# Retention and gated feed-forward block: ScalarE scales the second tile's input, and the second tile's queries and scores move behind the weights' sums

### What does this kernel compute?

```python
def _L0_attn_ref(x, Wq, bq, Wk, bk, Wv):
    q = jnp.einsum('bsh,oh->bso', x, Wq) + bq
    k = jnp.einsum('bsh,oh->bso', x, Wk) + bk
    v = jnp.einsum('bsh,oh->bso', x, Wv)
    D = decay_mask(seq_len, GAMMA, x.dtype)          # GAMMA**(i-j) for i >= j, else 0
    scores = jnp.einsum('bqh,bkh->bqk', q, k) * D[None]
    return jnp.einsum('bqk,bkh->bqh', scores, v)

def _L0_ffn_ref(x, w1_w, w1_s, w2_w, w2_s, h1_w, h1_s, h2_w, h2_s, w3_w, w3_s):
    h = silu(_tlin(x, w1_w, w1_s)) * _tlin(x, w2_w, w2_s)   # _tlin: x @ w.T * s, w in -1, 0, 1
    h = gelu(_tlin(h, h1_w, h1_s), approximate=False)
    h = gelu(_tlin(h, h2_w, h2_s), approximate=False)
    return _tlin(h, w3_w, w3_s)

x = x + _layernorm(_L0_attn_ref(_layernorm(x), ...))
x = x + _layernorm(_L0_ffn_ref(_layernorm(x), ...))
```

### What was edited?

The scaling of the second tile's input (`xs_normed(t1)`) leaves VectorE; VectorE computes the shift instead, and ScalarE scales with scale and bias, two chunks before and two after `first_r(1)`. The third tile's statistics, aggregation, variance and scaled mean stand ahead of, or among, the first tile's attention statistics instead of being spread to the end of its second norm. On TensorE the product for `v` stands before `first_retained(0)`, the second tile's queries stand behind the flag's products, and its scores behind the first tile's first gated layer; the idle products (`keep_warm`) change in number. On ScalarE the order of the copies and sums follows.

```diff
+        second_shift = sem("second_shift")
...
             nc.gpsimd.tensor_tensor(silu_s[:], half_s1[:], scales[:, S_2:S_2 + K], ALU.mult).then_inc(silu_s_done, 1)
-
-            wait(pool, xs_done, count(t1))
             w_rounded(1, range(2))
             half_inverse_root(1, 0)
             half_inverse_root(1, 1)
+            inverse_root((1, 0), 0)
             w_rounded(1, range(2, 4))
             half_inverse_root(2, 0)
             half_inverse_root(2, 1)
             wait(pool, x2_done, count(t0))
-            inverse_root((1, 0), 0)
             w_rounded(2, range(4))
...
+            def second_xs(chunks):
+                act.wait_ge(second_shift, 1)
+                for c in chunks:
+                    last = nc.scalar.activation(xs[1][:, c, 0:P - 1], x_in[1][:, c, 0:P - 1], ACT.Identity,
+                                                bias=norm0[:, 1, c:c + 1], scale=norm0[:, 0, c:c + 1])
+                if CHUNKS - 1 in chunks:
+                    last.then_inc(xs_done, 1)
...
-            first_r(0)
             act.wait_ge(av_ps, 2)
             nc.scalar.activation(v[:], ps_h[0][:, 0:P], ACT.Copy).then_inc(av_done, 1)
+            first_r(0)
+            second_xs((0, 1))
             first_r(1)
+            second_xs((2, 3))
             low_summed(1)
+            low_summed(2)
+            low_summed(3)
             xsT_copied(t1)
-            low_summed(2)
-            y_copied(t1)
-            low_summed(3)
             act.wait_ge(flag_ps, 1)
             nc.scalar.activation(flag[0:1, :], ps_att[0][0:1, 0:1], ACT.Copy).then_inc(flag_done, 1)
+            xs_normed((1, 0), (0, 1))
             first_x2T(0)
+            y_copied(t1)
             first_x2T(1)
+            xs_normed((1, 0), (2, 3))
             act.wait_ge(half_s1_done, 1)
             tanh_half(t0, 0)
             tanh_half(t0, 1)
-            xs_normed((1, 0), (0, 1))
             silu_rounded(t0, 0)
             tanh_half(t0, 2)
-            xs_normed((1, 0), (2, 3))
             silu_rounded(t0, 1)
+            tanh_half(t0, 3)
             r_copied(t1)
-            tanh_half(t0, 3)
             silu_rounded(t0, 2)
...
-            xs_normed(t1)
+            dve.wait_ge(ln_rstd[0], count(t1))
+            nc.vector.scalar_tensor_tensor(norm0[:, 1, :], mean_var[:, 0, :, 0], -1.0, norm0[:, 0, :], mult, mult).then_inc(second_shift, 1)
+            third_stats(range(CHUNKS))
             half_attn_stats(0)
-            third_stats((0,))
+            aggregated((1, 0), 0)
             half_aggregated(1, 0)
             half_variances(1, 0)
             half_attn_stats(1)
-            third_stats((1,))
+            shifted_variances((1, 0), 0)
             half_aggregated(1, 1)
             half_variances(1, 1)
             half_residual(0)
-            third_stats((2,))
             half_x1_stats(0)
             half_residual(1)
             half_aggregated(2, 0)
             half_variances(2, 0)
             half_x1_stats(1)
-            third_stats((3,))
+            xs_scaled_mean((1, 0))
             half_aggregated(2, 1)
             half_variances(2, 1)
             half_x2(0)
-            aggregated((1, 0), 0)
             half_x2(1)
-            shifted_variances((1, 0), 0)
...
             scores_masked(t1)
             state_chain(t1)
-            xs_scaled_mean((1, 0))
             dve.wait_ge(silu_s_done, 1)
...
                 first_x2_transposed(1)
-                keep_warm(ps_att[0], 2)
                 gated_layer(t0, 0)
+                score_blocks(t1)
                 gated_layer(t0, 1, queries_in_bank=False)
                 retained(t1, (0, 1))
...
             first_scores(1)
-            first_retained(0)
             pe.wait_ge(wv_aug_done, 1)
             pe.wait_ge(tri_in, 16)
             nc.tensor.matmul(ps_h[0][:, 0:P], wv_aug[:], table[:, C_CENTRE:C_CENTRE + P], start=True, stop=True).then_inc(av_ps, 1)
+            first_retained(0)
...
             xs_transposed(t1)
             outer_products(t1)
-            keep_warm(ps_att[0], 3)
-            queries(t1)
-            keep_warm(ps_att[0], 6)
-            score_blocks(t1)
+            keep_warm(ps_att[0], 12)
             pe.wait_ge(low_sums_done, len(PIECES))
...
             last.then_inc(flag_ps, 1)

+            queries(t1)
             first_x2_transposed(0)
```

More of the change, by code:

```diff
@@ L787, in x_stats @@
                 variances(tile, 0)
[L789 to L796, removed]
             def state_chain(tile):
```

### What does the profiler show before the change?

One profiled execution on the slowest core, in us unless ns is written; L12 is line 12 of the kernel. 1 busy time (PEld: TensorE's weight loads), 2 busy tenths in 40 slices (PEclk: granted clock), 3 DMA queues, 4 the chain that ended last, 5 costly groups with the idle time before them and its releaser, 6 DMA issues.

```text
span 446.1 us, 8086 instructions
## 1 busy us (share of the span) xinstructions
PE 434.5 (97%) x2272; PEld 362.5 (81%) x2272; DVE 362.4 (81%) x1074; ACT 322.4 (72%) x585; POOL 265.0 (59%) x225
## 2 busy tenths in 40 slices
PE   8899999999999999999999999999999999999993
PEld 8778878888888888888888888888888888888782
DVE  6887978899888889888888988889898887876534
ACT  3675877787777787677778777787876778767862
POOL 3655675466675656767465676746567665444652
PEclk9999999999999999999999999999999999999997
DMA  8200012111121211112131111212111120100011
GB/s 289 102 0 26 1 48 95 48 58 51 49 83 47 94 47 47 47 47 94 47 94 47 47 47 47 94 47 94 47 47 47 47 96 1 48 0 1 1 47 51
DMA packets 25447, 25.38 MB, mean 57 GB/s; under 512 B 3152, under 2 KB 19920, under 8 KB 25168
## 3 DMA queue, kind: packets, MB, share of 16 engines
q1 hardware_dynamic: 24720, 24.63, 16.6%
q10 hardware_dynamic: 704, 0.47, 0.4%
HBM read 16.92 MB, written 4.24 MB: 47 GB/s over the span
## 4 chain that ended last, share of the span: by engine, by line
PE 84%; ACT 4%; DVE 3%; issue 2%; POOL 1%; POOLq 0%; DVEq 0%; ACTq 0%
PE ps_h L1243 47%; PE ps_z L1243 18%; PE ps_att L1204 3%; PE ps_z L1173 3%; PE ps_att L1215 3%; PE ps_att L1193 3%; PE ps_att L1206 2%; PE ps_att L1183 2%; PE ps_att L1154 1%; PE ps_z L1154 1%; ACT ha_hi L572 1%; DVE gate L852 1%; DVE h_a L860 1%; DVE ha_lo L777 1%; ACT tanh_z L566 1%
## 5 line engine op out<-in xcount | busy, mean ns | idle before, releaser
L584 ACT ACTIVATE h_g<-ps_h,scales 128x512 f32<-128x512 f32 x127 | 87.4, 688 | 59.7 <-PE ps_h L1243 59.3
L1243 PE MATMUL ps_h<-ha_hi,w_hi 128*128 128x512 f32 x256 | 102.0, 398 | 0.1
L1243 PE MATMUL ps_h<-hb_hi,w_hi 128*128 128x512 f32 (+1 forms) x256 | 101.7, 398 | 0.0
L1243 PE MATMUL ps_h<-ha_lo,w_hi 128*128 128x512 f32 x256 | 100.2, 392 | 0.6 <-DVE ha_lo L777 0.5
L1243 PE MATMUL ps_h<-hb_lo,w_hi 128*128 128x512 f32 (+1 forms) x256 | 99.4, 389 | 0.0
L379 POOL TENSOR_TENSOR hc_lo<-h_g,hc_hi 128x512 fp32r<-128x512 f32 x47 | 61.4, 1305 | 48.5 <-DVE ha_lo L777 26.2
L379 POOL TENSOR_TENSOR hb_lo<-h_g,hb_hi 128x512 fp32r<-128x512 f32 x48 | 60.9, 1283 | 23.7 <-ACT hb_hi L586 16.0
L373 POOL TENSOR_TENSOR rstd<-var_eps,neg_half 128x4 f32<-128x4 f32 x45 | 45.5, 1011 | 34.9 <-DVE var_eps L774 33.1
L777 DVE TENSOR_TENSOR ha_lo<-h_a,ha_hi 128x512 fp32r<-128x512 f32 x59 | 50.9, 862 | 9.7 <-ACT ha_hi L572 9.0
L566 ACT ACTIVATE tanh_z<-ps_z,half_s 128x512 f32<-128x512 f32 x63 | 43.4, 689 | 19.5 <-PE ps_z L1243 19.5
L1243 PEld LDWEIGHTS ps_h<-ha_lo,w_hi 128*128 128x128 f32 x256 | 48.2, 188 | 11.3 <-DVE ha_lo L777 1.8
(11 more groups left out here) (188 smaller groups left out, 811.0 us busy)
## 6 DMA issues: line engine op xcount, KB each, us to landing
rows_all<-rows SPq DMA_DIRECT2D x12, 512.0 KB, 3.6
x_late<-x SPq DMA_DIRECT2D x15, 256.0 KB, 2.4
out<-result SPq DMA_DIRECT2D x15, 256.0 KB, 2.6
x_in<-in_x SPq DMA_DIRECT2D x14, 256.0 KB, 2.8
xT<-in_xT SPq DMA_DIRECT2D x12, 256.0 KB, 3.0
w_raw<-in_ffn_w SPq DMA_DIRECT2D x2, 1024.0 KB, 9.7
w_raw<-in_ffn_w SPq DMA_DIRECT2D x1, 512.0 KB, 6.5
x_third<-in_x SPq DMA_DIRECT2D x1, 256.0 KB, 6.8
```

The source lines that it names most:

```text
L584: nc.scalar.activation(h_g[m][:], ps_h[m % 2][:], ACT.Gelu, scale=s_m).then_inc(done, 1)
L1243: return nc.tensor.matmul(out, w, half if exact else half.bitcast(F32), start=start, stop=stop)
```

### How long did it take before?

| | |
|---|---|
| median of 3 runs | 448.1 us (447.83 to 448.2) |
| the profiled execution | 448.12 us, span in the trace 446.1 us |
| TensorE busy | 434.5 us (97% of the span) |
| VectorE, ScalarE, GpSimd busy | 362.4, 322.4, 265.0 us |
| chain that ended last, by engine | PE 84%, ACT 4%, DVE 3%, issue 2%, POOL 1% |
| granted TensorE clock, mean | 0.995 of full speed |

### Faster or slower?

The kernel needs nearly the same time, 0.31% more.

The kernel after takes 449.64 us (median of 7 runs, 449.08 to 450.19), the kernel before 448.2 us in the same runs (447.82 to 448.95): a ratio of 1.0031, 95% interval 1.0021 to 1.0041. The change costs about 1.4 us.

A forecast was written before the change was run, and what follows sets the result against it. TensorE limits the steady loop, so only its saturation point (31.81 us before) counts: 21.82 + 0.3 + 1.05 + 1.16 + 0.68 + 0.92 gives 25.9, plus 7.2 about 33.1, 1.3 us later: 449.4 us, between 448.2 and 450.6.

The forecast's parts named there:

- its sum: First gated layer at 21.82 us, terms to first gate at 25.9, then 7.2 us: end near 33.1, 1.3 us later.
- The main cause: VectorE's queue: second tile's mask (0.68 us) and state chain (0.92) precede the first gate and wait for later scores.
- The way to the end: VectorE after the first gate: four rounds of gate and product (4 x 1.46 us), last rounding and low part (0.64 + 0.70).
- VectorE's freed time does not reach the end: Work taken off VectorE brings first tile's x2 forward a few tenths of a microsecond, not expected to reach the end.
- the weights' sums on ScalarE: ScalarE: these sums still gate the branch; second tile's copies leave that queue, but four scalings enter it.
- The stated way to the other side: x2's second half and gated layer over 1.5 us earlier, at 20.3, fewer ScalarE copies: 447.2 us; chance of faster 0.14.
- how much later the first gate starts: VectorE's first gate: 25.9 us after, where mask and state chain ended at 23.57 before; 2.3 us later.
- what the stretch behind the gate absorbs: First gate to last low part: 7.2 us needed, 8.24 before, so about 1.0 us of waiting absorbs part of 2.3.

### Why was the prediction right?

It forecast 449.4 us, 1.2 us more than before (in its sum 1.3), and 449.64 us was measured, 1.4 us more. The cause that it named, mask and state chain waiting for scores that come late, is the one that the runs show. Of the way from there to the end it saw only half, and two sizes in its sum were off and cancelled; that the number came so near is in part luck.

Places are counted below from a point ahead of which both kernels do the same work, ScalarE's second copy of the first tile's `y`, at 8.71 us in the trace before and 9.41 us in the trace after.

- **The main cause, right.** The second tile's score products were moved behind the first tile's first gated layer. VectorE works in order and has the mask and state chain of that second tile ahead of the first gate; after the change it stands idle for 1.78 us waiting for the scores. Counted from the common point, the first gate starts 1.32 us later and VectorE's last low part ends 1.25 us later, and TensorE's long layers follow. With the score products directly ahead of that gated layer instead of directly behind it, nothing else changed, the kernel took 448.42 us instead of 449.64 us; with queries and scores put back where they were, 448.11 us; with their move alone, 450.23 us. The page "TensorE: Matmul & The Clock Gate" of the Trainium skill, in the table at its head, calls VectorE's queue a strict FIFO. The trace agrees: the input of the gate was there at 24.01 us, and the gate ran at 25.82 us, after work that stood ahead of it.
- **The way to the end, seen in half.** The prediction led the delay through VectorE alone: first gate, four rounds, last low part. TensorE waits for the same state chain, 0.79 us, before the second tile's retained products, and then has no wait until the end of the stretch; the chain that ended last goes this way. Before and after:

```profile
23.74 0.43 PE L1204 MATMUL ps_att<-scores,xs 128*128 128x128 f32 x2
...
23.80 0.67 DVE L852 SCALAR_TENSOR_TENSOR gate<-tanh_z,ps_z 128x512 f32<-128x512 f32 x1
```

```profile
26.05 0.46 PE L1202 MATMUL ps_att<-scores,xs 128*128 128x128 f32 x2 [0.79 <-DVE state L805]
...
28.86 0.69 DVE L852 SCALAR_TENSOR_TENSOR gate<-tanh_z,ps_h 128x512 f32<-128x512 f32 x1 [0.20 <-ACT tanh_z L565]
...
30.68 0.69 DVE L852 SCALAR_TENSOR_TENSOR gate<-tanh_z,ps_z 128x512 f32<-128x512 f32 x1 [0.35 <-ACT tanh_z L565]
```

From the common point the retained products start 1.61 us later (16.64 against 15.03 us). VectorE's third and fourth gates stand idle for `tanh`, whose input TensorE delivers, so that an earlier first gate alone would hardly have helped. Nor would earlier retained products alone: TensorE's fourth gated half starts at 28.75 us and needs the second round's product, which VectorE ended at 28.66 us. The two ways lie within 0.1 us of each other, and no run moves one without the other.

- **VectorE's freed time does not reach the end, right, but for another reason.** Scaling the second tile on ScalarE and the early norm of the third tile brought the last half of x2 forward by 0.73 us from the common point, but the queries' product (1.12 us) then stood ahead of x2's transposes on TensorE, and the first gated layer began only 0.24 us earlier. The prediction's reason was the weights' sums on ScalarE, for which the branch waits; in the kernel after they end 0.34 us earlier than before (9.66 against 10.00 us from the common point), and the gated layer waits 1.04 us for ScalarE's copy of x2T, not for the branch. Without the move of queries and scores these parts gave a ratio of 0.9993 (0.9984 to 1.0001): no gain that the runs can tell from none. The stated way to the other side, a gated layer 1.5 us earlier, did not occur.
- **First size off: how much later the first gate starts.** The prediction had 2.3 us; the traces show 1.32 us. It added 0.3 us because the copy of y stands between two evictions of x2T; the gated layer in fact started 0.24 us earlier, which is 0.54 us of the difference. The rest is small: in the kernel before, the gate began 0.23 us behind the state chain's end, from which the prediction counted, since VectorE worked out the third tile's scaled mean in between; and gated layer, scores, mask and chain took 0.2 us less than their sum.
- **Second size off: what the stretch behind the gate absorbs.** The prediction let 1.0 us of waiting in that stretch absorb part of the delay. It absorbed 0.07 us: from the start of the first gate to the end of the last low part it is 8.00 us in the kernel before and 7.93 us in the kernel after, where the prediction's sum had 7.2 us. New waits took the place of the old: the 0.20 and 0.35 us ahead of the third and fourth gates, and 0.91 us ahead of the last low part, where the sum had 0.64 us for ScalarE's rounding. There VectorE waits for GpSimd's low part of the third round, which ends at 33.03 us, 0.21 us behind ScalarE's last rounding; ScalarE's copy of r (30.55 to 31.14 us) stands ahead of the third rounding that GpSimd needs. And TensorE has no room there either: from 26.05 us on its chain has no wait until it meets that low part at 33.8 us. The prediction looked at VectorE's sum alone.

Of TensorE's standing idle at the place of the loss, these are the windows from 25 to 30 us: the kernel after first, then the kernel with the scores ahead of the gated layer (stretch and its length, then busy us of PE, its weight loads, DVE, ACT, POOL, and the granted clock):

```profile
25.00:30.00 5.00, 4.21 (x29) 3.59 (x28) 4.62 (x10) 2.57 (x5) 1.86 (x2) 1.00 0.00 0
```

```profile
25.00:30.00 5.00, 5.00 (x36) 4.46 (x35) 4.35 (x7) 3.90 (x7) 2.78 (x3) 1.00 0.00 0
```

TensorE loses 0.79 us there to the wait for the state chain; in the other kernel it is busy throughout. The other kernel's score products fall where TensorE otherwise waits for x2T: ahead of the gated layer it stands idle for 1.04 us in the kernel after, and for 0.68 us with the scores there. The granted clock reads 1.00 in both, and a 128x512 product takes 0.39 to 0.40 us in the middle of a row of them in both, so the clock has no part in the loss.

### What carries over to other kernels?

Before a product is moved down TensorE's queue, look for what the next engine has queued behind its result: here the scores themselves were urgent for nobody, but mask and state chain stood ahead of the first gate in VectorE's order, and 1.78 us of idle time followed. Look also for what stands behind the product's consumers in TensorE's own queue: the retained products waited 0.79 us there. Swapping two neighbours gave the whole loss back here. When a delay is set against slack further on, count the slack on every engine that the stretch passes through; a sum for one engine gave 1.0 us of it, and there was 0.07.

### What did the runs show of the hardware that was not expected?

The first 9 us, the same work in the five kernels that were traced, differ by up to 1 us from trace to trace, two thirds of what the change costs: ScalarE's second copy of the first tile's `y`, the entry into the part that was changed, starts between 8.64 and 9.61 us. The causes are different ones. In the trace of the kernel after, the first products on TensorE ran slowly for longer. The timeline of TensorE before, then after:

```profile
1.14 4.33 PE L1470 MATMUL ps_z<-state 128*128 128x128 f32 x22 [1.14 <-DVE state L993]
...
5.92 0.61 PE L1225 MATMUL ps_z<-table 128*128 128x128 f32 x4
```

```profile
1.14 5.06 PE L1468 MATMUL ps_z<-state 128*128 128x128 f32 x22 [1.14 <-DVE state L993]
...
6.42 1.06 PE L1223 MATMUL ps_z<-table 128*128 128x128 f32 x4
```

The same four products took 0.61 and 1.06 us. The granted clock in the windows reads 1.00 in both, so the rows do not show at which of its two levels TensorE ran; the durations suggest the lower one in the second. The Trainium skill, "TensorE: Matmul & The Clock Gate", Part 1, says that the moment at which the array leaves its slow state at the start differs between runs of one kernel, which would fit. With queries and scores put back, and with their move alone, the entry was later still (9.61 and 9.50 us), but there VectorE stood idle for 0.79 and 0.72 us ahead of an early variance. That variance reads the table of constants, and so does a copy on GpSimd, which the profile shows waiting for the table's transfer; the kernel before, then the kernel with queries and scores put back:

```profile
3.80 0.32 POOL L479 COPY xs<-table 128x4 f32<-128x4 f32 x2 [3.36 <-DMA table<-in_table]
```

```profile
5.34 0.32 POOL L480 COPY xs<-table 128x4 f32<-128x4 f32 x2 [4.90 <-DMA table<-in_table]
5.38 0.48 DVE L1014 TENSOR_SCALAR var_eps<-mean_var,eps_col,table 128x2 f32<-128x2 f32 x2 [0.79 <-issue]
```

From issue to landing this transfer took 4.0 and 3.9 us in these two traces, against 2.5 us in the traces before and after. So the late entry there comes from the table's late landing; why it landed late stays open. Two single traces of such a kernel should be compared from a common point behind its start.
